# Cross-attention and a mixture of experts: adding straight into the output, and the last batch's places read back in two parts

## What was changed

The adds go straight to the output: each batch's residual rows are stored there, `acc` and the eight copies at the end are gone. The empty places of an expert no longer all name spare rows for the adds. For each expert and partition VectorE keeps a token that the expert doesn't serve (`unserved`, kept up at the end of `place_ranks`), and `add_to` holds the table with the empty places replaced by it; the gates of such a row are zero in the gathered spare row. The picking of columns by TensorE is gone too: ScalarE reads two more numbers of a list per tile, its table column and that of six tiles ahead, and copies the column of `token_of` and of `add_to` itself.

The first two experts' weights are loaded during the last attention round and split in the tail round; the routing of the batch before runs one step earlier in that round (`ROUTE_AT`), with its ranks placed and scattered inside the round. Of the last batch's sixteen scatters the six of `first_experts` go first, then the part of the table of the first three experts (48 columns) is read back; four more scatters follow, and the last six after the fourth gather. The rest of the table is read back when these have landed, and is wanted by the second expert.

```diff
-            sp.wait_ge(moe_done, 1)
-            for n in range(COPIES):
-                sp.dma_start(out_rows[rows, :], acc_d[rows, :]).then_inc(out_done, 16)
+            sp.wait_ge(token_sent, T // P * TOP_K * 16 + 16 - (TOP_K - FIRST) * SC * 16)
+            sp.dma_start(token_of[:, 0:FIRST_COLS], places[:, 0:FIRST_COLS]).then_inc(first_back, 16)
+            sp.wait_ge(late_sent, (TOP_K - FIRST) * SC * 16)
+            sp.dma_start(token_of[:, FIRST_COLS:COLS], places[:, FIRST_COLS:COLS]).then_inc(places_back, 16)
...
+                if r.last:
+                    scatter(b - 2, q, range(SC * TOP_K))
+                    add_x(b, q, r.m, 0)
+                    add_x(b, q, r.m, 1)
+                    scatter(b - 1, 1 - q, range(per))
+                    add_x(b, q, r.m, 2)
+                    add_x(b, q, r.m, 3)
+                    scatter(b - 1, 1 - q, range(per, SC * TOP_K))
+                    return
...
-            scatter(B - 1, (B - 1) % 2, range(SC * TOP_K))
-            pool.wait_ge(token_sent, T // P * TOP_K * 16 + 16)
-            pool.dma_start(token_of[:, :], places_d.rearrange("(p c) o -> p (c o)", p=P)).then_inc(places_back, 16)
+            first_experts = [c * TOP_K + k for k in range(TOP_K - FIRST, TOP_K) for c in range(SC)]
+            other_experts = [at for at in range(SC * TOP_K) if at not in first_experts]
+            scatter(B - 1, (B - 1) % 2, first_experts)
+            scatter_late(other_experts[:4])
...
-            pool.wait_ge(tiles_ready, 1)
-                gather(i % 4, tile_tokens[:, i:i + 1] if i < 4 else gather_idx[:, i % 4:i % 4 + 1])
+                if i in (0, 3):
+                    pool.wait_ge(idx_ready, 1 if i == 0 else 2)
+                gather(i % 4)
+                if i == 3:
+                    scatter_late(other_experts[4:])
...
-                pool.indirect_dma_start(acc_d, bass.IndirectOffsetOnAxis(tokens.bitcast(U32), 0), y[slot], None,
+                pool.indirect_dma_start(out_rows, bass.IndirectOffsetOnAxis(tokens.bitcast(U32), 0), y[slot], None,
...
-            pe.wait_ge(places_back, 16)
-            for c in range(COL_PARTS):
-                m = pe.transpose(tk_ps[:, c * P:(c + 1) * P], token_of[:, c * P:(c + 1) * P], ident[:, :])
-            for c in range(COL_PARTS):
-                m = pe.matmul(tq_ps[:, 0:TILE_COLS], tokens_T[:, c * P:(c + 1) * P],
-                              chosen[:, c * TILE_COLS:(c + 1) * TILE_COLS], start=(c == 0), stop=(c == COL_PARTS - 1))
+            pe.transpose(tq_ps[0:E, 0:P], unserved[:, :], ident[:, :]).then_inc(unserved_ps, 1)
+            pe.transpose(tk_ps[:, 0:E], unserved_T[:, :], ident[0:E, 0:E]).then_inc(unserved_back, 1)
...
-                e = expert_of(i + 2)
+                e, ahead, column = expert_of(i + 2), column_of(i + 6), column_of(i)
-                act.copy(add_idx[:, bass.ds(slot, 1)], tile_tokens[:, bass.ds(i, 1)])
+                act.copy(add_idx[:, bass.ds(slot, 1)], add_to[:, bass.ds(column, 1)])
...
+                for c in range(SC):
+                    step(dve.tensor_scalar(unserved_in[:, c, :], mask[:, c, :], 0.5, token[:, c:c + 1],
+                                           ALU.is_lt, ALU.mult))
+                settle()
+                for c in range(SC):
+                    step(dve.tensor_tensor(unserved[:, :], unserved[:, :], unserved_in[:, c, :], ALU.max))
+                    settle()
...
+            column = dve.value_load(lists[0:1, 3:4], min_val=0, max_val=COLS)
+            dve.wait_ge(first_back, 16)
+            dve.tensor_copy(gather_idx[:, 0:3], token_of[:, 0:3]).then_inc(idx_ready, 1)
+            dve.tensor_copy(gather_idx[:, 3:4], token_of[:, bass.ds(column, 1)]).then_inc(idx_ready, 1)
```

More of the change, by code:

```diff
@@ L45, in flamingo_block @@
     MAX_TILES = T * TOP_K // P + MIN_TILES * E
-    COPIES = 8
     P_BITS, COL_BITS = P.bit_length() - 1, COLS.bit_length() - 1
-    COL_PARTS = COLS // P
-    TILE_COLS = 2 * P
+    TILES = 2 * P
     X_AHEAD = 6
     Y_RING, Y_AHEAD = 8, 4
+    FIRST = 3
+    FIRST_COLS = FIRST * PLACES
     SLOT_BITS = SLOT.bit_length() - 1
@@ L150, in flamingo_block @@
         assert MAX_TILES % 8 == 0 and MAX_TILES // 8 <= OCTS and 8 * OCTS + 9 <= 2 * P
[L151 to L155, removed]
+        assert MAX_TILES + 4 + X_AHEAD <= TILES <= LIST_E
+        token_of = sb("token_of", [P, COLS + 1])
+        add_to = sb("add_to", [P, COLS + 1], I32)
         spare_no = sb("spare_no", [P, 1])
-        pad_token = sb("pad_token", [P, TILE_COLS])
-        tile_tokens = sb("tile_tokens", [P, TILE_COLS], I32)
+        unserved = sb("unserved", [P, E])
+        unserved_in = sb("unserved_in", [P, SC, E])
+        unserved_top = sb("unserved_top", [E, 1])
+        unserved_T = sb("unserved_T", [E, P])
         gather_idx = sb("gather_idx", [P, 4], I32)
         add_idx = sb("add_idx", [P, Y_RING], I32)
-        chosen = attn[:, :, :].rearrange("p g n -> p (g n)")
-        vals_wide = xnT[:, :, :].rearrange("p c d -> p (c d)")[:, 0:TILE_COLS]
+        replace = attn[:, :, :].rearrange("p g n -> p (g n)")[:, 0:COLS]
         x_ring = probs_both
@@ L201, in flamingo_block @@
         gates_ready = sem("gates_ready")
-        N_FILLS = 18
+        N_FILLS = 19
         N_CONSTS = N_FILLS + 6
@@ L241, in hold @@
             eng.sem_inc(s, 1)
+        ROUTE_AT = {False: {("X", 0): 3, ("X", 1): 4, ("L", 0): 5, ("R", 0): 7},
+                    True: {("X", 0): 2, ("X", 1): 3, ("L", 0): 4, ("R", 0): 6}}
         def uses_of_round(first, last, tail_only=False):
@@ L251, in uses_of_round @@
                     if not first:
-                        order += {3: [("X", 0)], 4: [("X", 1)], 5: [("L", 0)], 7: [("R", 0)]}.get(j, [])
+                        order += [u for u, at in ROUTE_AT[last].items() if at == j]
                 if not last:
@@ L299, in flamingo_block, with tiles_of_experts @@
         SCORE_SCALE = float(DH) ** -0.5
-        def tiles_of_experts(eng, tile):
+        def tiles_of_experts(eng, tile, then):
             start = eng.alloc_register("first_tile")
@@ L317, in expert @@
                 tile(last, None, last_splits)
-            with eng.Fori(0, E - 2) as e:
+            expert(0, 1, 2)
+            then()
+            with eng.Fori(1, E - 2) as e:
                 expert(e, e + 1, e + 2)
@@ L377, in _ @@
             sp.wait_ge(consts, 1)
-            part = 2 * P // 4
+            part = P // 4
             for n, stored in enumerate(x1_stored + rows_stored):
@@ L393, in body @@
                 b, q = r.b, r.q
+                if r.tail_only:
+                    loaded(1)
+                    sp.sem_inc(w_ready, 1)
                 if not r.first:
                     wait(sp, x1_ready, b * GROUPS)
-                    sp.dma_start(cut(acc_d, b - 1, 1).rearrange(batch_rows, p=P),
+                    sp.dma_start(cut(out_rows, b - 1, 1).rearrange(batch_rows, p=P),
                                  x1[1 - q][:, :, :]).then_inc(x1_stored[1 - q], 16)
@@ L409, in body @@
                     insert_max(r.t("M") + 1, 1 - q)
-            rounds(sp, body)
+                if r.last:
+                    load_expert(0, 0)
+                    load_expert(1, 1)
             def load_expert(e, slot):
@@ L423, in load_expert, with loaded @@
                     sp.dma_start(w_dn[half, at + D:at + 2 * D], down[P:I, :]).then_inc(w_in, 16)
+            def loaded(e):
                 sp.wait_ge(w_in, (e + 1) * 80)
                 sp.sem_inc(w_ready, 1)
-            load_expert(0, 0)
-            load_expert(1, 1)
+            rounds(sp, body)
+            places = places_d.rearrange("(p c) o -> p (c o)", p=P)
+            sp.wait_ge(token_sent, T // P * TOP_K * 16 + 16 - (TOP_K - FIRST) * SC * 16)
+            sp.dma_start(token_of[:, 0:FIRST_COLS], places[:, 0:FIRST_COLS]).then_inc(first_back, 16)
+            sp.wait_ge(late_sent, (TOP_K - FIRST) * SC * 16)
+            sp.dma_start(token_of[:, FIRST_COLS:COLS], places[:, FIRST_COLS:COLS]).then_inc(places_back, 16)
             with sp.Fori(1, E // 2) as n:
@@ L434, in _ @@
                     load_expert(n * 2 + slot, slot)
-            sp.wait_ge(moe_done, 1)
-            out_rows = out.rearrange("b s d -> (b s) d")
-            for n in range(COPIES):
-                rows = slice(n * T // COPIES, (n + 1) * T // COPIES)
-                sp.dma_start(out_rows[rows, :], acc_d[rows, :]).then_inc(out_done, 16)
-            sp.wait_ge(out_done, COPIES * 16)
+                    loaded(n * 2 + slot)
         @block.gpsimd
@@ L447, in _ @@
             pool.memset(zeros[:, :], 0.0).then_inc(consts, 1)
-            pool.iota(token_of[:, :].rearrange("p (c o) -> p c o", o=2), pattern=[[0, COLS // 2], [P, 2]],
-                      base=SPARE, channel_multiplier=1, allow_small_or_imprecise_dtypes=True).then_inc(consts, 1)
-            pool.iota(col_no[:, :], pattern=[[P, COL_PARTS]], base=0, channel_multiplier=1,
```

(168 more changed lines are left out.)

47 lines of the change are left out of this document (11 added, 36 removed).

## The program it belongs to

```python
x = x + tanh(g_xattn) * attention(layernorm(x), ctx, ctx)   # x: 8 x 256 x 512, 32 heads on 8
# experts: E = 32, top 8, hidden width 192
probs = softmax(layernorm(x) @ router_w.T)
rw, sel = top_k(probs, 8)
rw = rw / sum(rw)
acc = 0
for e in range(32):
    w_e = sum(where(sel == e, rw, 0))
    h = silu(xn @ w_gate[e]) * (xn @ w_up[e])
    acc = acc + (h @ w_down[e]) * w_e
x = x + tanh(g_ffn) * acc
```

## Baseline

| | before |
|---|---|
| runs, median | 1084.31 us |
| profiled execution | 1087.0 us |
| its span | 1085.3 us |
| mean granted TensorE clock, share of full speed | 0.919 |
| TensorE matmul busy | 931.6 us (86%) |
| VectorE busy | 720.2 us (66%) |
| ScalarE busy | 642.2 us (59%) |
| GpSimd busy | 595.3 us (55%) |
| TensorE busy, 440 to 479 us (clock 0.54) | 8.33 of 39 us |
| TensorE busy, 500 to 1060 us (clock 1.00) | 559.60 of 560 us |

### Profiler output for the unedited kernel

How to read it: one execution, slowest core, us unless ns; L and a number is a source line. 1 busy time by engine, 2 the same in 40 slices (tenths; PEclk the granted TensorE clock), 3 DMA queues, 4 the chain that set the end, 5 groups by cost and what they waited for, 6 DMA issues and landing times.

```text
span 1085.3 us, 27728 instructions
## 1 busy us (share of the span) xinstructions
PE 931.6 (86%) x6044; PEld 779.2 (72%) x6045; DVE 720.2 (66%) x1835; ACT 642.2 (59%) x1541; POOL 595.3 (55%) x569
## 2 busy tenths in 40 slices
PE   4799795979798784149999999999999999999990
PEld 4566573757566542049999999999999999999990
DVE  7777776787767725607666776767676677666650
ACT  4587584757576462116666676666666666666650
POOL 5221334344444446635776676766767667677651
PEclk9799897989798986559999999999999999999996
DMA  3202202020101001527989999999999999999776
GB/s 115 76 1 67 83 6 88 0 86 21 42 21 43 31 14 41 166 66 169 230 183 218 211 219 211 204 218 207 220 218 202 223 201 225 206 203 192 130 128 177
DMA packets 68737, 145.53 MB, mean 134 GB/s; under 512 B 13104, under 2 KB 15664, under 8 KB 68560
## 3 DMA queue, kind: packets, MB, share of 16 engines
q0 software_dynamic: 36928, 79.56, 37.8%
q1 hardware_dynamic: 31760, 65.39, 18.6%
HBM read 96.57 MB, written 52.00 MB: 137 GB/s over the span
## 4 chain that ended last, share of the span: by engine, by line
PE 53%; POOL 2%; issue 1%; DMA 1%; ACT 0%; DVE 0%; POOLq 0%; ACTq 0%
PE s_max L863 9%; PE s_max L867 9%; PE s_max L872 9%; PE s_exp L887 7%; PE s_exp L891 6%; PE t_ps L849 6%; PE s_exp L889 3%; PE o_ps L855 3%; POOL places L527 2%; DMA acc<-q_stage,add_idx 0%; DMA probs<-expert_rows,tile_tokens 0%; PE tq_ps L840 0%; DMA token_of<-places 0%; POOL acc L582 0%; PE tk_ps L835 0%
## 5 line engine op out<-in xcount | busy, mean ns | idle before, releaser
L582 POOL DMA_INDIRECT acc<-q_stage,add_idx x144 | 227.8, 1582 | 136.8 <-DMA acc<-q_stage,add_idx 94.6
L579 POOL DMA_INDIRECT probs<-expert_rows,gather_idx x142 | 165.4, 1165 | 55.0 <-issue 41.5
L1169 DVE TENSOR_REDUCE maxima<-s_max 128x2 f32<-128x512 f32 x240 | 156.4, 687 | 42.6 <-PE s_max L678 31.8
L962 ACT ACTIVATE probs<-s_exp 128x512 f32<-128x512 f32 x256 | 144.1, 608 | 64.2 <-PE s_exp L695 62.8
L527 POOL DMA_INDIRECT places<-token_of_row,place x128 | 125.8, 983 | 49.8 <-issue 37.5
L1037 ACT CAST xT_hi<-t_ps 128x512 fp32r<-128x512 f32 x146 | 85.8, 588 | 110.2 <-PE t_ps L849 107.6
L1452 DVE CAST hT_hi<-o_ps 128x256 fp32r<-128x256 f32 x144 | 60.8, 422 | 119.3 <-PE o_ps L855 119.3
L872 PE MATMUL s_max<-qT,xT_lo 128*128 (+1 forms) x580 | 138.2, 360 | 0.0
L1068 ACT ACTIVATE q_stage<-s_exp,w_tok x144 | 99.2, 689 | 61.8 <-PE s_exp L891 61.6
L695 PE MATMUL s_exp<-qT,kT 128*128 128x512 f32 x256 | 111.8, 486 | 23.2 <-DMA qT<-maxT 15.5
L863 PE MATMUL s_max<-qT,xT_hi 128*128 (+1 forms) x580 | 126.8, 341 | 0.8 <-ACT xT_hi L1037 0.8
(11 more groups left out here) (182 smaller groups left out, 1623.7 us busy)
## 6 DMA issues: line engine op xcount, KB each, us to landing
w_gu<-in_L_ffn_w_gate SPq DMA_DIRECT2D x32, 384.0 KB
w_gu<-in_L_ffn_w_up SPq DMA_DIRECT2D x32, 384.0 KB
w_dn<-in_L_ffn_w_down SPq DMA_DIRECT2D x32, 256.0 KB
w_dn<-in_L_ffn_w_down SPq DMA_DIRECT2D x64, 128.0 KB
expert_rows<-rows_sb SPq DMA_DIRECT2D x8, 544.0 KB, 2.8
x_in<-in_x SPq DMA_DIRECT2D x8, 512.0 KB, 4.9
x_res<-in_x SPq DMA_DIRECT2D x8, 512.0 KB, 4.4
acc<-x SPq DMA_DIRECT2D x8, 512.0 KB, 3.3
```

Of the source, the lines that this page charges most:

```text
L579: pool.indirect_dma_start(xg[slot], None, rows_d, bass.IndirectOffsetOnAxis(tokens.bitcast(U32), 0)).then_inc(x_got[slot], 16)
L582: pool.indirect_dma_start(acc_d, bass.IndirectOffsetOnAxis(tokens.bitcast(U32), 0), y[slot], None, compute_op=ALU.add).then_inc(y_sent[slo ...
L962: act.activation(probs[j % 2][:, c, half * 2 * S:(half + 1) * 2 * S], s_exp[half], ACT.Exp, scale=SCORE_SCALE).then_inc(sexp_free, 1)
L1169: dve.tensor_reduce(maxima[:, c, 4 * j + 2 * i:4 * j + 2 * i + 2], banks[u % len(banks)][:, :].rearrange("p (a s) -> p a s", a=2), AX.X, A ...
```

## On the chip

The kernel now needs 2.0% more time.

The kernel became slower: 1105.93 us (median of 4 runs, 1104.7 to 1109.09) against 1084.34 before (median of 4), a ratio of 1.0199 with a 95% interval of 1.0172 to 1.0227.

What follows compares the result with a forecast made beforehand. TensorE was taken to bound the expert tiles, with GpSimd setting the pace between attention and tiles. The sum was 1084.3 - 16.8 - 12.7 - 5.4 - 4.5 + 3 = 1048 us, range 1037 to 1059.

Steps and rivals of the forecast that it cites:

- ScalarE's two more register loads per tile: Expert tiles: strongest way to slower; 0.35 us per tile beyond the 0.64 wait adds 50 us, about 1098; slower 0.04.
- Places to first gather: Between attention and tiles, where GpSimd sets the pace: savings of 12.7, 5.4 and 4.5 us before the first gather.
- Ten scatters off the path: Last batch's scatters on GpSimd: ten of sixteen move behind the read-back, 10 x 1.27 = 12.7 us saved.
- the turning by TensorE replaced: Between places read back and first gather: 6.75 us shrinks to a column copy and issue, about 1.3; 5.4 saved.
- an earlier start with a shorter pause: Last batch's scatters: begin some 2.5 us sooner, GpSimd's 4.36 us pause may shrink by 2; 4.5 us in the sum.
- The end: After the last add: copy of accumulator to output, from 1068.48 to 1085.3, goes whole; 16.8 us saved.
- The attention rounds: Every attention round: four more VectorE steps cost some 3 us in all, by estimate.

## Afterwards

### Why the prediction was wrong

The forecast was 1048 us (1037 to 1059); the changed kernel takes 1105.93, and it turned the other way.

**The step that failed: ScalarE's two more register loads per tile entered the sum at nothing.** This is the main cause of the slowdown. The prediction named them as the strongest way to a slower kernel, asked for 0.35 us per tile over a wait of 0.64, put 50 us on it, and gave slower a chance of 4%. But the price could be read ahead of the result: the kernel before makes one such load per tile, and the view by source line of its trace lists its parts (ns minimum, median, maximum):

```profile
L1041 ACTq FUSED_REGOPS  x205: 46/163/182, 486.4 to 1057.6; - x103
L1041 ACTq TENSOR_LOAD <-lists x144: 274/285/971, 486.5 to 1057.0; - x144
```

By the medians that is 0.45 us for a load. Two of them are 0.9 us per tile against a wait of 0.64 ahead of the cast, and the 0.26 over it would be 37 us in 144 tiles: an estimate from rows that lay open, and a term that is not nothing. In the chain of the changed kernel a load takes 0.61 us with the small steps and gaps around it, two of them 1.23. The real slack was larger too, about 0.9 by estimate; ScalarE also waited for TensorE elsewhere in the tile. So two loads go past it by 0.30 us, which is 43 us in 144 tiles. The kernel before with nothing but two such loads added took 1128.56 us, 42.9 more; the changed kernel with its three loads put into one word took 1066.35, 39.6 less than the changed kernel and 1.8% (1.5 to 2.2) less than the kernel before. So the two loads are enough for the loss, and without them it is gone; the adds into the output are not to blame. Even without them the kernel took 18 us more than the forecast; most of it lies in the end and the attention rounds, below.

Busy shares would not have warned. "Perfetto Trace Analysis" of the Trainium skill, section "Identifying the Most-Contended Engine", takes occupancy as a fair measure for ScalarE of how close it is to its roofline, and says to optimize the engine with the highest occupancy first. Here the measurement differs: in the tiles ScalarE's busy time fell from 357 to 307 of 550 us as it became the engine that sets the pace. It did fewer tiles in that time (128 casts of `xT_hi` in place of 138), and its sequencer's register work counts as idle.

**Places to first gather: right in sum, in part by luck.** Ten scatters off the path (12.7), the turning by TensorE replaced (5.4) and an earlier start with a shorter pause (4.5) were to bring 22.6 us; the stretch from the last batch's final places to the first gather went from 39.17 to 16.54 us, by 22.6. The pieces missed both ways. From the second scatter to the last one that the first gather needs, the time fell by 13.8 us (18.89 to 5.05). From the landing of the places to the first gather it fell by 4.5 (6.75 to 2.30). The earlier start and the pause gave 2.9: the first scatter followed the places by 1.19 us in place of 2.77, and GpSimd's pause behind it was 3.04 in place of 4.36. The rest, 1.4, was not in the sum: the part of the table landed 4.01 us after the last scatter that it needs was issued, the whole table 5.44 after. The indices were ready at 459.1, and the first gather came at 461.14, behind the last of four late scatters: at most 2 us more were there.

**The end: right in kind, too large by half.** The 16.8 us from the issue of the copy to the end were counted as gone. From the start of the last add to the end it was 21.6, and is still 10.5 without a copy. What closes the program takes the difference, 5.7. The view by source line lists the engines' last instructions; first GpSimd's of the kernel before, then of the changed one (duration in ns, start in us):

```profile
L57 POOLq DRAIN  x1: 5217/5217/5217, 1068.5 to 1068.5; - x1
```

```profile
L58 POOLq DRAIN  x1: 4972/4972/4972, 1097.7 to 1097.7; - x1
```

GpSimd drains its queue for some 5 us behind its last wait. Before, this ran beside the copy, which SyncE issued from 1068.48 on; without the copy it is the last thing on the path, from 1097.7 to the end. The term is 11.1 in place of 16.8.

**The attention rounds: mis-sized.** Four more VectorE steps per round were put at 3 us in all. The last places came 8.3 us later, and 12.7 later where the steps alone were added to the kernel before, which then took 1096.69 us. The steps stand at the end of a round, ahead of VectorE's statistics of the next batch, which started 1.0 us later for them; each round grew by 2.2 us, and TensorE's waits for VectorE's maxima by 8.0 us over five rounds. The rounds of the changed kernel grew as much (10.9 us over five, 11.2 with the steps alone). That its last places came earlier than with the steps alone lies mostly ahead of the third round, which it reached 2.8 us sooner; why wasn't isolated. From the eighth round's maxima to the last places it took 60.51 us, against 61.35 before and 61.77 with the steps alone, so the earlier routing seems to have brought the last places forward by about 1 us at most. The 8.3 is the figure of one execution: in that of the changed kernel with its three loads put into one word, the attention rounds being the same, the last places came 10.9 us later than before.

With these sizes the sum is 8.3 - 22.6 + 43.05 - 11.1 = +17.6 us. That it is the difference of the two profiled spans proves nothing, since the four pieces are cut out of these spans; that the two loads make nearly all of the 43.05 is shown by the two runs above: 41.1 came with the loads alone, and 41.1 went with them.

### What to carry to other kernels

Price a register load like an instruction on the engine that makes it: here 0.61 us each, in order with the engine's other work, and not counted in the busy shares; its duration stands in the trace of any kernel that already makes one. Compare it with the engine's slack per turn of the loop, not with its busy share, and expect a threshold: one more load per tile cost 4 us in 144 tiles, a second one 37 to 39 more. Several small numbers that are wanted at one time can travel in one word and be taken apart by shifts and masks, which here gave back 39.6 us.

### What was not expected of the hardware

A load's duration is not steady: the view by line of the changed kernel has its two added loads at 272 ns at least, 280 in the median and 1012 at most.

```profile
L1067 ACTq FUSED_REGOPS  x578: 42/147/182, 466.5 to 1087.3; - x193
L1067 ACTq TENSOR_LOAD <-lists x290: 272/280/1012, 465.9 to 1086.9; - x145
```

What the long ones wait for, the profile doesn't show. And GpSimd's closing drain, 5.22 us before and 4.97 in the changed kernel, lies on the path only in the latter, where no other engine works longer; in the kernel before, a copy of 16.8 us beside it had hidden it.
